# Softmax maxima of a head pair: one reduction over both heads, or one for each head

## The diff under test

The reduction over 112 x 1948 scores with two maxima per row becomes two reductions over 112 x 974 scores with one each. Each is followed by the multiplication that makes its bias, which is now one column wide. The exponential of head a waits for the bias of head a. The order of everything else is as before.

```diff
@@ exponent (ScalarE)
                 def exponent(ts, a):
-                    act.wait_ge(bias_ready, ts + 1)
+                    act.wait_ge(bias_ready, 2 * ts + a + 1)
                     if ts:
                         act.wait_ge(p_lo_done, 2 * ts + a - 1)
@@ maxima (VectorE)
                 def maxima(ts):
                     dve.wait_ge(s_full, ts + 1)
-                    nc.vector.tensor_reduce(mx[0:QT], sc[0:QT, :, :, 0:KH], AX.XY, ALU.max).then_inc(mx_ready, 1)
-                    dve.wait_ge(mx_ready, ts + 1)
-                    nc.vector.tensor_scalar(nbias[0:QT], mx[0:QT], scales[0:QT, NSIGMA:NSIGMA + 1], None, ALU.mult).then_inc(bias_ready, 1)
+                    for a in range(2):
+                        own = slice(a, a + 1)
+                        nc.vector.tensor_reduce(mx[0:QT, own], sc[0:QT, a, :, 0:KH], AX.XY, ALU.max).then_inc(mx_ready, 1)
+                        dve.wait_ge(mx_ready, 2 * ts + a + 1)
+                        nc.vector.tensor_scalar(nbias[0:QT, own], mx[0:QT, own], scales[0:QT, NSIGMA:NSIGMA + 1], None, ALU.mult)\
+                            .then_inc(bias_ready, 1)
```

## The program it belongs to

```python
logits = jnp.einsum('bhqd,bhkd->bhqk', q * attn_scale, k * attn_scale)
w = jax.nn.softmax(logits.astype(jnp.float32), axis=-1).astype(logits.dtype)
out = jnp.einsum('bhqk,bhkd->bhqd', w, v)
...
x = x + _L0_xcond_ref(ctx_1024, _layernorm(x, axis=-1), cond_1024, cond_1024, ...)
x = x + _L0_ffn_ref(_layernorm(x, axis=-1), ...)
```

## Where the time went without the edit

| | |
|---|---|
| median of 3 executions | 1525.33 us (1525.2 to 1526.6) |
| profiled execution, its own time | 1532.38 us |
| its span | 1530.6 us |
| PE busy (matmul) | 1368.7 us, 89% |
| DVE busy (VectorE) | 1167.1 us, 76% |
| ACT busy (ScalarE) | 1022.0 us, 67% |
| POOL busy (GpSimd) | 73.7 us, 5% |
| reductions of the score maxima (DVE, x128) | 279.6 us |
| exponentials (ACT, x256) | 295.2 us |

### Its profile

One profiled execution on the slowest core, in us unless ns is written; L12 is line 12 of the kernel. 1 busy time (PEld: TensorE's weight loads), 2 busy tenths in 40 slices (PEclk: granted clock), 3 DMA queues, 4 the chain that ended last, 5 costly groups with the idle time before them and its releaser, 6 DMA issues. The chain is left out here.

```text
span 1530.6 us, 28844 instructions
## 1 busy us (share of the span) xinstructions
PE 1368.7 (89%) x11485; PEld 927.4 (61%) x11485; DVE 1167.1 (76%) x1919; ACT 1022.0 (67%) x1592; POOL 73.7 (5%) x240
## 2 busy tenths in 40 slices
PE   2597999999999999999999999999999998448788
PEld 2464677667766776677667766776677656324344
DVE  7756788778877887888778877887787767516868
ACT  2636876787678767876788678867886656406771
POOL 0000000100010001000100010001000000000015
PEclk9798999999999999999999999999999999668999
DMA  7015567766676667566756675677564866633032
GB/s 272 7 53 97 96 121 137 135 114 121 137 136 107 118 142 140 108 112 145 137 112 118 140 135 113 117 141 140 109 117 90 168 119 113 120 107 118 10 99 84
DMA packets 493857, 180.13 MB, mean 118 GB/s; under 512 B 468989, under 2 KB 471853, under 8 KB 492701
## 3 DMA queue, kind: packets, MB, share of 16 engines
q1 hardware_dynamic: 493724, 178.29, 57.0%
HBM read 46.92 MB, written 13.89 MB: 40 GB/s over the span
## 5 line engine op out<-in xcount | busy, mean ns | idle before, releaser
L769 ACT ACTIVATE p_parts<-probs,linv 112x974 f16<-112x974 f32 x256 | 278.3, 1105 | 129.1 <-DMA p_t<-p_parts 111.7
L902 DVE SCALAR_TENSOR_TENSOR p_parts<-probs,linv,p_parts 112x974 f16<-112x974 f32 x256 | 305.3, 1228 | 31.6 <-ACT p_parts L769 31.2
L761 ACT ACTIVATE probs<-sc,nbias,scales 112x974 f32<-112x974 f32 x256 | 295.2, 1160 | 44.1 <-DVE p_parts L902 39.6
L891 DVE TENSOR_REDUCE mx<-sc 112x2 f32<-112x1948 f32 x128 | 279.6, 2185 | 56.9 <-PE sc L701 53.5
L641 PE MATMUL pj<-wkv_hi,xt_hi 128*128 128x256 f16 x1024 | 281.6, 275 | 0.0
L642 PE MATMUL pj<-wkv_lo,xt_hi 128*128 128x256 f16 x1024 | 281.2, 275 | 0.0
L643 PE MATMUL pj<-wkv_hi,xt_lo 128*128 128x256 f16 x1024 | 280.9, 274 | 0.0
L641 PE MATMUL pj<-xt_hi,wkv_hi 128*128 128x487 f16 x512 | 191.1, 373 | 1.2 <-DVE xt_lo L867 0.8
L642 PE MATMUL pj<-xt_lo,wkv_hi 128*128 128x487 f16 x512 | 190.6, 372 | 0.0
L643 PE MATMUL pj<-xt_hi,wkv_lo 128*128 128x487 f16 x512 | 189.9, 371 | 0.0
L716 PE MATMUL ob<-p_t,v_hi 128*64 128x224 f16 x2048 | 163.4, 264 | 13.4 <-DMA p_t<-p_parts 7.1
(11 more groups left out here) (172 smaller groups left out, 2175.3 us busy)
## 6 DMA issues: line engine op xcount, KB each, us to landing
rows<-in_ctx SPq DMA_DIRECT2D x8, 1280.0 KB
kv_raw<-in_L_xcond_Wkv SPq DMA_DIRECT2D x4, 1024.0 KB, 9.0
p_t<-p_parts SPq DMA_TRANSPOSE x256, 4.6
rows<-in_x SPq DMA_DIRECT2D x8, 448.0 KB
x_res<-in_x SPq DMA_DIRECT2D x8, 448.0 KB, 3.8
x_scratch<-x_res SPq DMA_DIRECT2D x8, 448.0 KB, 4.3
xn_scratch<-x_res SPq DMA_DIRECT2D x8, 448.0 KB, 4.2
rows<-xn_scratch SPq DMA_DIRECT2D x8, 448.0 KB, 5.2
```

The lines of the kernel that those rows point to most:

```text
L761: nc.scalar.activation(probs[0:QT, a, :].rearrange("q (n k) -> q n k", n=2), sc[0:QT, a, :, 0:KH], ACT.Exp, bias=nbias[0:QT, a:a + 1], sca ...
L769: nc.scalar.activation(p_parts[0:QT, a, 0, 0:KEYS], probs[0:QT, a, :], ACT.Copy, scale=linv[0:QT, a:a + 1]).then_inc(p_hi_done, 1)
L891: nc.vector.tensor_reduce(mx[0:QT], sc[0:QT, :, :, 0:KH], AX.XY, ALU.max).then_inc(mx_ready, 1)
L902: nc.vector.scalar_tensor_tensor(p_parts[0:QT, a, 1, 0:KEYS], probs[0:QT, a, :], linv[0:QT, a:a + 1], p_parts[0:QT, a, 0, 0:KEYS], ALU.mul ...
```

## Forecast, written ahead of the run

The prediction took TensorE as the bound in the scored steps (busy 196.04 of 200 us). It added 1.5 us in the last steps and 4.8 in the batches, less about 1 absorbed: 1530.5 us, range 1525.8 to 1541.

## On the chip

The edit cost 1.3% of the run time.

The changed kernel takes 1543.99 us (1542.63 to 1545.55), the kernel before 1525.26 us: a ratio of 1.0127, interval 1.0112 to 1.0142, or 18.7 us slower. That is outside the range of the prediction, which had the right side and, with 5.2 us, less than a third of the size. The profiled execution before (1532.38 us) is itself 7 us above its median, so what follows is read step by step and not from the two totals.

A forecast was written before the change was run, and what follows sets the result against it.

The forecast's parts named there:

- The first step: ScalarE's exponentials: none starts earlier, as the first needs a low part behind both maxima; 39.6 of 44.1 us idle ended there.
- the very first step: First scored step of the kernel: the one exception, where an exponential may start earlier; no size given.
- VectorE's block was to grow from 2.36 to 2.66 us: VectorE ahead of the low parts: two short maxima with biases add 0.30 us a step, 38 us over 128 steps.
- The sum: Whole kernel: 1.5 us in the last steps plus 4.8 in eight batches, 6.3 us slower, less about 1 absorbed.
- two places in each batch: TensorE held by a delayed split or exponential: 8 x 2 x 0.30 = 4.8 us by estimate.
- Most of the added time was to fall into slack: VectorE in the scored steps: most of 38 us added is hidden, since it idles 37 of 200 us.
- extra 1.5 us in the last steps: Last steps, closed chain of scores, maxima, low part, exponentials: some 5 steps pay 0.30 us each.

## Looking back

### Why the prediction was right on the side and wrong on the size

The main cause: splitting the maxima makes VectorE's block ahead of the low parts 0.31 us longer, and that delay reaches TensorE six times in a batch, not twice, with falls of TensorE's clock on top. Of the 17.3 us by which the scored steps (first maxima to last) grew in the trace, the six delays make 13.0 and four falls of the clock 6.7, with 2.4 taken off elsewhere. A kernel with the joint maxima and one useless reduction that lengthened the block by 0.30 us took 1548.56 us, 21.7 over the kernel before timed beside it, with the same +0.30 us in the same six of sixteen steps; the change itself is 18.7 us slower. The block is the stretch from the start of the maxima to the start of the low parts of the step before; steps are numbered from 0 to 15 in each of the eight batches.

- The first step was that no exponential starts earlier, since the first one needs the low part that stands behind both maxima. This was right. ScalarE waited 50.2 us for that low part after, 39.6 before, and apart from the very first step (1.03 us earlier, as the prediction allowed) the exponentials mostly started 0.3 us later, counted from the start of their maxima. With each low part moved between the two heads, the first exponential did start 1.0 us earlier, but the second, which the next scores wait for, 0.3 us later, and the kernel took 1551.05 us.
- VectorE's block was to grow from 2.36 to 2.66 us. This was right: it took 2.67. A reduction over 974 elements took 1.166 us for an estimated 1.16. Two of them take 2.33 us against 2.19 for the joint one, a fixed 0.15 us for one more instruction, and the second bias costs about as much again. The Trainium skill, Perfetto Trace Analysis, section Optimizing Scalar/DVE Operations, gives about 125 ns of fixed cost for a VectorE instruction on PSUM; the trace, with 0.15 us, is close to that. The same section says that where VectorE isn't saturated but causes bubbles on other engines, breaking up instructions may allow work to be completed sooner. VectorE was 76% busy here and did cause them; breaking up made them longer, because nothing could use the first piece: the first exponential still waited for a low part behind both pieces.
- The sum put two places in each batch where a delayed split or exponential holds TensorE, at 0.30 us each: 4.8 us. This is the step that failed. The two places were an estimate and not counted. The waits of TensorE in the kernel before already name four: for the low part of the second product's result (o_lo, 0.2 us at most), for the exponentials (0.9), and for the low parts of the projections (q_lo, 1.5, and k_lo, 0.5), each about once a batch. All four ended on work behind the delayed block, and each grew by 0.3 us. A fifth, for k_lo in step 15, went from 0.12 to 0.42 us. In step 14 TensorE did not wait before and then stood 0.23 us for q_lo. These six places came to 13.0 us over the eight batches (44 of 48 show the 0.30 us), where the sum had 4.8.
- Most of the added time was to fall into slack. This is true of ten steps in sixteen, which moved by about 0.01 us or by amounts that cancel, but VectorE's idle share (37 of 200 us) says nothing of the other six.
- The sum had no term for the clock. Behind an idle time of 1.82 us, where it had been 1.51, the granted clock fell to half in four of seven batches, which cost 1.67 us each: 6.7 us in the profiled execution. With the joint maxima put back in step 7 only, the idle time was 1.58 us, no step 7 saw a fall, and the scored steps took 7.2 us less than with the full change.
- The forecast's extra 1.5 us in the last steps was too much: from step 11 of the last batch to its last maxima the trace gained 0.45 us.

How often the clock fell at this place is seen only in the profiled executions: four times in step 7 with the change, three with the useless reduction that lengthened the block by 0.30 us, two with the maxima split in step 7 alone. The unprofiled executions agree in size: the mean granted clock was 0.959 in all three of the changed kernel, against a median of 0.962 (0.960 to 0.966) in 18 of the kernel before. That is about 5 us of full clock lost, or three more falls, by estimate. How the 18.7 us divide exactly stays open.

### What to carry to other kernels

A delay on an engine with slack is priced by the waits of the bound engine that end on it: read them one by one, count how many places a batch they stand in, and charge each the full delay, because a place that is already waiting has no slack left. A place that just fails to wait has little: two of the six here showed almost no wait before. Ask what else the receiver of an earlier result waits for; if that stands behind the whole group, splitting the group adds its fixed costs and frees nothing, as here. And look at how long the bound engine stands before its matmuls: a gap that grew by 0.31 us here cost 1.97 us where the clock fell.

### What the runs showed of the hardware

- TensorE's clock fell to half after idle times of 1.82 us in some batches and not in others, with the same instructions around them (batches 1 and 2 of the changed kernel: granted clock 0.66 and 1.00 over the 5 us behind). Step 7 of the profiled executions gives a series: after 1.51, 1.58 and 1.68 us (the kernel before, the joint maxima put back there, a short useless reduction) it fell in none of 21 batches, after 1.82 us in 9 of 21, and after 2.43 us (low parts moved between the heads) in 6 of 7. One fall cost 1.67 us.
- Most step-by-step times of one core repeat to 0.01 us from batch to batch and even from kernel to kernel, which makes a difference of 0.13 us in one step readable. The last batch and a few others (step 3, for one) moved by 0.3 us and more.
- A reduction that doesn't depend on the one before it starts on VectorE before the end of that one in the records. In the kernel with an extra reduction over 224 scores it started at 581.54 us, where the reduction from 579.44 lasts 2.19 us, and the bias followed 0.30 us behind its start, but the block grew by 0.17 us only.
